# Loading the attention output weights straight from float32, without a bfloat16 copy in DRAM

**Profiler page.** One profiled execution on the slowest core, in us unless ns is written; L12 is line 12 of the kernel. 1 busy time (PEld: TensorE's weight loads), 2 busy tenths in 40 slices (PEclk: granted clock), 3 DMA queues, 4 the chain that ended last, 5 costly groups with the idle time before them and its releaser, 6 DMA issues.

```text
span 2816.7 us, 45793 instructions; the slowest of 8 cores (2809.9 to 2816.7 us)
## 1 busy us (share of the span) xinstructions
PE 2744.4 (97%) x14944; PEld 1430.4 (51%) x14944; DVE 1672.4 (59%) x2444; ACT 1113.4 (40%) x1671; POOL 69.1 (2%) x132
## 2 busy tenths in 40 slices
PE   6999999999999999999999999999999999999997
PEld 5566766766854444444444444444444444444443
DVE  5646456455356667666666665675765767443444
ACT  3322323222278888888845333332333321000003
POOL 0000000000000000000100000000000000000000
PEclk9999999999999999999999999999999999999998
DMA  8976676676333444322545645676654664735357
GB/s 211 230 154 179 163 182 201 224 193 189 121 94 91 118 115 114 86 87 76 167 119 169 126 82 93 125 150 110 118 116 80 146 129 161 172 83 116 76 130 272
DMA packets 75522, 392.12 MB, mean 139 GB/s; under 512 B 9376, under 2 KB 9376, under 8 KB 50080
## 3 DMA queue, kind: packets, MB, share of 16 engines
q0 software_dynamic: 19200, 178.79, 34.4%
q1 hardware_dynamic: 56096, 210.41, 21.6%
HBM read 462.51 MB, written 96.53 MB: 198 GB/s over the span
## 4 chain that ended last, share of the span: by engine, by line
PE 91%; DMA 4%; DVE 2%; ACT 1%; issue 1%; DVEq 0%; SPq 0%; ACTq 0%; POOLq 0%
PE ps L929 27%; PE ps L697 21%; PE ps L999 16%; PE ps L829 7%; PE ps L762 7%; PE ps L801 6%; PE ps L835 3%; DMA xe<-x_all 1%; PE ps L641 1%; DMA wk_bf<-raw 1%; PE ps L939 1%; ACT P L1162 1%; PE ps L661 1%; DMA raw<-wvb 1%; DMA raw<-wkb 1%
## 5 line engine op out<-in xcount | busy, mean ns | idle before, releaser
L1162 ACT ACTIVATE P<-ps 128x1024 bf16<-128x1024 f32 x512 | 519.7, 1027 | 93.5 <-PE ps L762 66.3
L929 PE MATMUL ps<-YB,uraw 128*128 128x512 bf16 x1488 | 331.3, 379 | 0.0
L829 PE MATMUL ps<-P,VB 128*128 128x512 bf16 x1024 | 302.6, 380 | 1.5 <-DVE Oun L1462 1.0
L1228 ACT COPY us<-ps 128x512 f32<-128x512 f32 x192 | 112.4, 586 | 445.5 <-PE ps L929 445.5
L1118 ACT COPY sc<-ps 128x256 f32<-128x256 f32 (+1 forms) x258 | 112.6, 437 | 427.5 <-PE ps L697 394.3
L1495 DVE TENSOR_TENSOR R<-P,P 128x1024 bf16<-128x1024 bf16 x256 | 176.7, 691 | 153.0 <-ACT P L1162 145.7
L1675 DVE TENSOR_TENSOR us<-ps,us 128x512 f32<-128x512 f32 x192 | 131.1, 690 | 213.0 <-ACT us L1228 114.6
L929 PE MATMUL ps<-YT,uS 128*128 128x512 bf16 x1024 | 233.5, 381 | 3.4 <-DVE YT L1557 3.4
L929 PEld LDWEIGHTS ps<-YB,uraw 128*128 128x128 bf16 x1488 | 145.6, 98 | 175.6
L762 PE MATMUL ps<-QT,km 128*128 128x512 bf16 x768 | 229.0, 380 | 3.6 <-ACT P L1162 2.4
L999 PE MATMUL ps<-comb,hs 128*128 128x512 bf16 x896 | 223.6, 379 | 0.4 <-DVE us L1675 0.4
(11 more groups left out here) (175 smaller groups left out, 3875.0 us busy)
## 6 DMA issues: line engine op xcount, KB each, us to landing
uraw<-w POOLq DMA_DIRECT2D x31, 2048.0 KB, 16.3
xf<-x_all SPq DMA_DIRECT2D x28, 1024.0 KB, 8.3
draw<-w2b POOLq DMA_DIRECT2D x13, 2048.0 KB, 14.8
raw<-wvb POOLq DMA_DIRECT2D x11, 2048.0 KB, 17.2
vd<-stg SPq DMA_DIRECT2D x16, 1024.0 KB, 17.4
VB<-vd SPq DMA_DIRECT2D x16, 1024.0 KB, 8.1
raw<-wkb POOLq DMA_DIRECT2D x6, 2048.0 KB, 18.8
kd<-stg SPq DMA_DIRECT2D x12, 1024.0 KB, 11.9
```

The lines of the kernel that those rows point to most:

```text
L829: last = e.matmul(bank(4 + hh), VB[h % 2][:, t * 128:(t + 1) * 128], P[m % 4][:, hh * 512:(hh + 1) * 512], start=(t == 0), stop=(t == TAU ...
L929: last = e.matmul(bank(b), left, token_part(p, YB, YT, kj, 0, 512), start=(p in ("P1", "P2", "P7") and kj == 0), stop=(kj == 7), skip_grou ...
L1162: e.activation(P[m % 4][:, :], ps[m % 2][:, :], AF.Exp, bias=EXP_SHIFT, scale=EXP_SCALE).then_inc(s_exp, 1)
```

**Timings so far.**

- Time, median of 3 runs: 2823.43 us (2818.22 to 3342.46)
- Profiled execution, its own time: 2818.21 us
- Span of its slowest core (core 7): 2816.7 us; the eight cores 2809.9 to 2816.7 us
- Mean granted TensorE clock: 0.991 to 0.994
- Busy: TensorE / VectorE / ScalarE / GpSimd: 97% / 59% / 40% / 2%
- Chain that ended last: PE 91%, DMA 4%, DVE 2%, ACT 1%
- DMA queue of GpSimd (q0): 178.79 MB, 34.4% of 16 engines
- DMA queue of SyncE (q1): 210.41 MB, 21.6% of 16 engines
- HBM read / written: 462.51 MB / 96.53 MB

**Reference program.**

```python
def attn(h, wq, bq, wk, bk, wv, bv, wo, bo):      # 16 heads of 128
    q, k, v = h @ wq.T + bq, h @ wk.T + bk, h @ wv.T + bv
    a = softmax(q k^T / sqrt(128)) v               # per head, over 4096 keys
    return a @ wo.T + bo                           # wo: 2048 x 2048

def ffn(y, W1, W2, W3):
    hidden = fwht(silu(y @ W1.T) * (y @ W3.T))     # 8192 wide
    return hidden @ W2.T

x = x + layernorm(attn(layernorm(x), ...))
x = x + layernorm(ffn(layernorm(x), ...))
```

**Change tried.** The copy of `Wo` in bfloat16 in DRAM, its sixteen casting DMAs (float32 DRAM to bfloat16 DRAM, four in each of heads 1, 3, 5 and 7, with the later ones reaching into the next head), and the semaphore that told of their end are gone. The sixteen loads of `Wo` in heads 14 and 15 are issued at the same turns as before, but read the float32 input and cast it on the way to SBUF: each reads 1 MB instead of 0.5 MB and writes the same 0.5 MB.

```diff
-    wo_bf = nc.dram_tensor("wo_bf", [4, 128, 8192], BF16).ap()
...
-        s_wc = sem("s_wc")
...
                     e.dma_start(out=qraw[1][:, :], in_=wqb[b // 2 + 1]).then_inc(s_rq[b // 2 % 2], 16)
-                    if b < 10:
-
-                        for z in range(4):
-                            e.wait_ge(s_sc, TAU * (b - 1) + 16 * z)
-                            e.dma_start(out=wo_bf[b // 2 - 1, :, z * 2048:(z + 1) * 2048],
-                                        in_=wob[b // 2 - 1, :, z * 2048:(z + 1) * 2048]).then_inc(s_wc, 16)
-                e.wait_ge(s_wc, 16 * 16)
                 e.wait_ge(s_pj, 7 * NB)
                 for c in range(4):
                     if c == 1:
...
                     for z in range(4):
                         e.wait_ge(s_sc, TAU * 14 + (0, 6, 20, 34)[c] + (3 * z if c else z))
                         e.dma_start(out=Wo[:, c * 8192 + z * 2048:c * 8192 + (z + 1) * 2048],
-                                    in_=wo_bf[c, :, z * 2048:(z + 1) * 2048]).then_inc(s_wo[c], 16)
+                                    in_=wob[c, :, z * 2048:(z + 1) * 2048]).then_inc(s_wo[c], 16)
```

**Estimate beforehand.** The prediction took TensorE to bound the kernel, with no slack to win a stall back: 0 us for the early casts plus about 6.5 us of stall at Wo gave +7 us, 2829 us, range 2819 to 2843.

**Outcome.** New time over old: 1.0058, so slower.

The changed kernel takes 2835.3 us at the median of 17 runs (2829.58 to 3200.92), the kernel before 2821.44 us in 17 runs beside it. The ratio is 1.0058, 95% interval [1.0044, 1.0073]: slower by 0.58%, some 16 us of 2821.44 (the medians are 13.9 us apart). That is inside the predicted range (2819 to 2843 us) and in the predicted direction, but the forecast of +7 us is less than half of those 16.

A forecast was written before the change was run, and what follows sets the result against it.

The forecast's parts named there:

- the forecast of +7 us: Whole kernel: the sum of the terms, 0.25% slower, inside 2%, with a chance of 0.97 for within 2%.
- The early copies in heads 1 to 8 cost nothing: Heads 1 to 8: taking out the sixteen casts removes traffic that held nobody up, counted as 0 us.
- the casts of these two blocks queue up and the second lands after its use: Heads 14 and 15: blocks 0 and 1 as casts end near 1398.5 us, against block 1's use at 1391.83.
- blocks 2 and 3 enough room: Late Wo loads: block 2 lands near 1412 us, its use having moved to 1417; block 3 has more room still.
- the size of the wait, 6.5 us: TensorE at blocks 0 and 1 of Wo: a stall of about 6.5 us, 0 to 2 of it at block 0.
- 34 us behind a start of 2: DMA from 1362.4 us: 2 us fixed, then 26 us for blocks 0 and 1 and some 8 for 2.5 MB more.
- the prediction's 346 GB/s: SyncE's queue, which casts nothing: 210.41 MB in 21.6% of 2816.7 us, taken as the rate for uncast loads.
- 26 us for the two blocks: Blocks 0 and 1 of Wo as casts: 13 us of transfer each, 2 x 13 us.
- the case beyond 2%: Late Wo loads: eight cores' casts at half rate, every block late, clock falls in gaps; near 2885 us, chance 0.02.
- the broadcast only as load on the engines: Heads 14 and 15: a broadcast row, with bo and the last V tile 2.5 MB, adds some 8 us of DMA.

**Why the direction was right and the size too small.**

**The early copies in heads 1 to 8 cost nothing: right.** TensorE was busy 16.00 of 16 us beside them, and with the copies put back into the changed kernel it took 2835.06 us, ratio 1.0042 [1.0028, 1.0056] to the kernel before, against 1.0058 [1.0044, 1.0073] without them. The intervals overlap.

**The main cause is that column blocks 0 and 1 of Wo land after the fixed turns of their first use.** In the changed kernel TensorE waits 7.0 to 10.8 us for them (mean of the cores 9.2), where the kernel before never waits. With only these two blocks loaded from a bfloat16 copy, and blocks 2 and 3 still cast, no core waits for Wo and the kernel takes 2823.07 us, ratio 0.9997 [0.9987, 1.0007]: the whole loss is gone. The prediction had this mechanism (the casts of these two blocks queue up and the second lands after its use), and rightly gave blocks 2 and 3 enough room.

**It is DMA time in a crowded stretch.** With one of the two blocks cast and the other copied, the waits sum to 4.5 us (block 0 copied) and 4.3 us (block 1 copied) at the mean, half of 9.2, and block 1 was late by 1.7 to 4.0 us even when it was not cast. From 1396 to 1412 us the DMA engines of the changed kernel (core 7) are at 1.02 to 1.04 of their capacity and land 155 to 176 GB/s, from float32 sources of twice those bytes, 310 to 352 GB/s. Full engines alone did not hold TensorE up: with blocks 0 and 1 copied they were at 1.00 for 18 us on core 7 and TensorE was busy 17.41 of them. The Trainium skill ("DMA: Bandwidth & Descriptors", Specifications) gives an HBM limit of about 358 GB/s for each core; the trace agrees roughly, with 352 GB/s at most on this core in windows of 4 us, and 366 in one such window of core 4. Whether that limit or the DMA engines themselves hold the casts back was not tried.

**The step that failed is the size of the wait, 6.5 us.** The prediction had block 1 ready 1398.5 - 1362.4 = 36 us after the first issue, and wanted 1391.83 - 1362.4 = 29.4 us after it. On the same core, core 7, it was used at 1404.05, after an issue at 1364.24: 39.8 us, so it was 10.4 us late. The 3.7 us that were missing lie in the DMA time that I had put at 34 us behind a start of 2. The trace shows the engines idle until about 1366.7 us (2.5 us), then at 1.01 of capacity for 37.2 us (columns: window and its length; busy us of TensorE, its weight loads, VectorE, ScalarE and GpSimd; granted clock, DMA share, GB/s):

```profile
1364.20:1366.70 2.50, 1.86 (x8) 0.38 (x6) 2.22 (x5) 2.50 (x4) 2.28 (x5) 1.00 0.02 2
...
1366.70:1403.90 37.20, 26.10 (x119) 10.35 (x119) 21.85 (x33) 25.97 (x27) 4.60 (x9) 0.95 1.01 190
```

37.2 us at 190 GB/s are 7.07 MB, where blocks 0 and 1 (2 x 2.10 MB), the V tile and the bias (2 x 1.05 MB) and the broadcast (0.52 MB) make 6.82 MB: some 0.25 MB of what was not waited for went along. The two queues in this window (packets, MB, share of the engines):

```profile
q0 software_dynamic: 1347, 5.45, 86.9%
q1 hardware_dynamic: 432, 1.58, 14.1%
```

SyncE's queue (q1) took 5.2 us for the V tile and the broadcast, 301 GB/s, where the prediction's 346 GB/s gives 4.5 us. GpSimd's queue (q0) took 32.3 us, where the prediction had 26 us for the two blocks and 3 for the bias. Of the gap, 1.3 us are the 0.21 MB of block 2 that went along, at the price of a cast, and some 2 us lie in the casts and the bias together. That split is worked out, not shown by a run of its own.

**The clock was not in the sum.** The prediction named its fall only for the case beyond 2%. On core 7 TensorE idles from 1395.2 to 1404.05 us, and the granted clock falls within that wait, from 1.00 to half (that is from 2.4 to 1.2 GHz), and is back at 1.00 by 1408 us (columns as above):

```profile
1396.00:1400.00 4.00, 0.00 (x0) 0.00 (x0) 2.79 (x4) 0.42 (x1) 0.26 (x1) 1.00 1.04 155
1400.00:1404.00 4.00, 0.00 (x0) 0.00 (x0) 0.00 (x0) 0.00 (x0) 0.00 (x0) 0.53 1.02 159
1404.00:1408.00 4.00, 3.95 (x12) 1.62 (x13) 0.26 (x1) 1.02 (x1) 0.00 (x0) 0.62 1.02 171
1408.00:1412.00 4.00, 4.00 (x21) 1.76 (x18) 1.83 (x4) 3.79 (x4) 0.38 (x1) 1.00 1.02 176
```

Two turns of the attention (128 keys each) took 1407.68 - 1404.05 = 3.63 us there, against 1383.89 - 1381.74 = 2.15 us in the kernel before, whose third product with Wo starts at

```profile
1383.89 0.38 PE L835 MATMUL ps<-Wo,attnT 128*128 128x512 bf16 x1
```

So 1.5 us were lost. The Trainium skill ("TensorE: Matmul & The Clock Gate", What's actually happening) describes this half rate after idling; the trace agrees, 0.53 from 1400 to 1404 us. Waits of 10.3 us and 1.5 us of slow clock make 11.8 of the 191.7 - 179.8 = 11.9 us by which the stretch from the first issue of a Wo load to the last product with Wo grew on this core. On cores 2 to 6 the growth beyond the waits is 0.8 to 4.4 us, most on core 3, where the clock falls twice: the wait is the large part, the clock the small one. With 42 idle products (9 us) in front of the wait for block 1 the granted clock stayed at 1.00 from 1395 to 1410 us on every core, and the kernel still took 2835.06 and 2835.80 us. As these products take as long as the wait that they replace, that run only speaks against a large part of the clock and does not size it.

**A second late load hides behind the first.** With the same casts but the blocks used 2 to 10 turns later, nobody waits for Wo, and yet the kernel takes 1.0028 [1.0008, 1.0049] of the time before. The 512 KB broadcast of the softmax sums lands late in the same crowd, VectorE waits 2.63 us for it on core 7, and through the buffers of P (the exponentials that ScalarE writes) that reaches TensorE as 2.82 us. In the changed kernel that chain costs nothing, as TensorE already stands still for Wo: its waits for ScalarE are 0.8 us there, as before. The prediction counted the broadcast only as load on the engines, not as something waited for.

**From the 9 to 14 us on single cores to the 16 us of the ratio.** Two of the twelve runs behind the ratio, the profiled one (2855.33 us) and one of 2856.64 us, have two cores some 25 us longer. The other ten average 2832.06 us, 12.5 us above the 2819.56 us of the kernel before (its runs from 2814.63 to 2823.43 us). With the copies put back the same difference is 12.3 us. So 12 to 13 us belong to the late loads, and the rest of the 16 to those two runs.

**What to carry to other kernels.**

A cast that moves from a stretch where nobody waits for it into one with DMA engines at 0.84 to 0.89 shows there as lateness, although fewer bytes move in all. For a load with a fixed turn of first use, add up all DMA time between the first possible issue and that turn, and count a cast by its source bytes: here casts alone landed 2.63 MB in 16 us with the engines full, about half the 346 GB/s at which SyncE's uncast loads moved. Keep what waits behind it in view: small loads in the same crowd come next. Here a copy of the first two blocks alone was enough for the time of before; the other two can be cast on load for nothing.

**What the runs showed of the hardware.**

In the profiled execution of the changed kernel cores 0 and 1 held a granted clock of 0.81 from about 1408 to 1568 us with TensorE busy for over 158 of these 160 us, while core 2 of the same die was at 0.99. Window of core 0, then of core 2 (columns as above):

```profile
1420.00:1560.00 140.00, 138.88 (x595) 61.39 (x605) 75.69 (x135) 61.79 (x75) 1.06 (x2) 0.81 0.44 127
```

```profile
1420.00:1560.00 140.00, 133.17 (x711) 63.50 (x708) 94.45 (x170) 70.05 (x92) 2.11 (x4) 0.99 0.55 155
```

That cost these two cores some 25 us (stretch 216.3 and 216.6 us against 189.6 to 193.6). The Trainium skill ("TensorE: Matmul & The Clock Gate", Seeing it yourself) tells of a limiter that takes a whole die to 13/16 of the clock (0.81); the trace agrees in the level and not in the reach, since it held two cores of the four. The kernel with the blocks used later has it too, on cores 2 and 3 and between 400 and 800 us, where nothing was changed (clock 0.93 over that window, against 1.00 on core 0). That speaks against the change as its cause. But it was seen in two of twelve runs of the changed kernel and one of nine with the blocks used later, and in none of the 27 runs of the kernel before that enter the comparisons of the experiments. (One earlier run of the kernel before took 2856.41 us, but the times of its single cores are not on record.) Whether the change makes it more likely stays open.
